# First item's mixing keys and values in and right behind the convolution loop, key banks per item, opening loads in three groups

## Chip, cores and metric

The kernel runs on the eight cores of one Trainium2 chip. Each core has its own five engines (TensorE or PE, VectorE or DVE, ScalarE or ACT, GpSimd or POOL, SyncE or SP) and works alone on its share of the batch. The metric is the device time in microseconds of the slowest core, the median over the runs.

## The reference, cut

A batch of 32 items of 256 tokens by 256 channels goes through four sublayers, each behind a layer norm without weights and with its own residual:

```python
x = x + cross_attention(ln(x), ctx, mask, Wq, bq, Wk, bk, Wv, bv, Wo, bo)   # 16 heads, 77 context rows
x = x + local_ffn(ln(x), wqkv, ..., w1, b1, w2, b2)                         # 2 layers: local attention + gated FFN, window 128
x = x + conv_attention(ln(x), ctx, ..., proj_W, proj_b)                     # 16 heads, causal scores through a 3x3 filter per head
x = x + mixing(ln(x), W_r, W_k, W_v, mu_r, mu_k)

def mixing(x, W_r, W_k, W_v, mu_r, mu_k):
    x_prev = x shifted by one token
    xr = mu_r * x + (1.0 - mu_r) * x_prev
    xk = mu_k * x + (1.0 - mu_k) * x_prev
    r = sigmoid(xr @ W_r.T)
    return r * (square(relu(xk @ W_k.T)) @ W_v.T)
```

The 3x3 filters come, by way of a small network, from the item's context rows.

## The kernel before, in words

**Tiles and steps.** Every core has four items and does them as two steps of `NB` = 2 items (`UNROLL` = 2 steps, written out one behind the other). An item is two token tiles of 128 rows (`NT` = 4 tiles a step), its channels two halves of 128 (`KD` = 2). A product is taken either into tokens (`to_tokens`, L556) or into columns (`to_columns`, L602); each fills one of the eight PSUM banks. `take` (L515) draws the bank from a ring in `RINGS` and waits until the bank's last reader is done. Ring 0 has banks 0 to 5, ring 1 banks 6 and 7, ring 3 banks 2 to 4.

**Order of the work.** Each engine has its own hand-written program (PE from L491, ACT from L1208, DVE from L1562, POOL from L2188, SP from L2319). They wait for each other through semaphores with counted due values (`signal`, `due`, `own`), so the order on an engine is the order in the text. A wait for a group of loads stands for all the loads of the group.

**The opening.** SP issues the loads of x, then the group "cross": identity, Wk, Wv, Wq, bk, bq, head_rows, bv, bo, mask_i, in this order, then "rotary". PE does 9 warm-up products on zeros, waits for the whole group (L506) and then takes the transposes of the normalised tokens (`first_features`, L648), `context_keys` (L622), `first_queries` of the first channel half, `context_values` (L632) and `first_queries` of the second half. ACT scales bq behind its wait for the group (L1213). DVE normalises the tokens, waits for the group, builds the mask's addend (`negm`), copies the features and spreads the keys by head (L1816). POOL waits for the group, adds bo to the tokens and multiplies 24 rotary products before the cross loop. The cross loop (`CROSS`, 16 units) takes scores (L645), maxima and exponentials, transposes and value products.

**The convolution loop.** `CONV` has 32 units, one per item and head; H = 16 belong to the first item. PE's loop runs u from -1 to 34 (L1099 on). In unit u it takes the filter's products of unit u+1 (L1119, with the operand `S4` from POOL, L2302), the transposes of the probabilities of unit u-1 (L1132), and every fourth unit `value_products` of four heads (L1081). Into the second half of the loop the first item's head transposes, projection (u = H+9), layer norm (`moments(5, 0)`, `normalised(5, 0)` at u = H+13) and features (`to_features(8, 0)` at u = H+14) are set. POOL's reciprocal root of this layer norm, `scale(5, 0)` (L2207), stands behind its loop.

**The end of a step.** Behind the loop PE takes the second item's head transposes, its projection (L565), the first item's gates (`mixed_gates(0, 0)`, W_r), some of the next step's first scores, the second item's features, its own keys and the first item's keys (`mixed_keys`, L1173, W_k; one bank for both items per channel half, ring 1), the second item's gates, and then the values of all four token tiles (W_v). `MIXED` (L48) gives the order in which ACT and DVE make the mixing inputs (`mixed`, L1527 and L2147: gates' and keys' input of each item). DVE squares the first channel half of the keys and ACT the second, each for both items at once. The four output tokens (gate times value, plus x, L2185) stand on DVE behind everything else of the step. Sigmoid and Exp on ACT need different tables; the load is put in by the compiler where the function changes (L1223).

## Time and profile before

| what | us |
|---|---|
| three timed runs | 813.1, 805.54, 812.59 |
| their median | 812.59 |
| the profiled execution, its own time | 788.63 |
| span of its slowest core (core 2) | 786.8 |
| spans of the eight cores | 776.9 to 786.8 |
| PE busy in the span | 707.5 (90%) |
| PE weight loads busy | 592.9 (75%) |
| DVE busy | 541.6 (69%) |
| ACT busy | 440.1 (56%) |
| POOL busy | 419.3 (53%) |

The page is that of core 2. Its chain of work that ended last lies on PE for 28% and on DVE for 13% of the span, and its costliest line is the filter's product at L1119 (1024 matmuls, 130.0 us). The busy shares are means over stages with different limits, so the stages are read from the timeline: each row gives a group's start, its busy time, and in brackets the engine's idle time before it with what ended it. The granted clock of PE is given as a share of full speed.

### The profile page before, as it was taken

To read this page: it belongs to the slowest core of one execution; us is meant where nothing else is said; L and a number is where in the kernel's file an instruction comes from. 1 tells how busy PE (TensorE), PEld (TensorE's weight loads), DVE (VectorE), ACT (ScalarE), POOL (GpSimd) and SP (SyncE) were. 2 spreads that over 40 slices of the span, in tenths; PEclk is the share of its full clock that TensorE was granted. 3 is DMA by queue.
4 is the path that set the end of the run, shared out by engine and by line. 5 is a ranking of instruction groups with operands and counts; after the bars stand their busy time and mean duration, and the time that the engine had idled before them with its cause. 6 is when DMAs were issued, how large, how long until landed. Compare 5 with 4: busy or idle time off the path is not lost.

```text
span 786.8 us, 14950 instructions; the slowest of 8 cores (776.9 to 786.8 us)
## 1 busy us (share of the span) xinstructions
PE 707.5 (90%) x5242; PEld 592.9 (75%) x5242; DVE 541.6 (69%) x1653; ACT 440.1 (56%) x993; POOL 419.3 (53%) x459
## 2 busy tenths in 40 slices
PE   5878899978889989999998988999889999999986
PEld 5556688756778868887876666898678988887855
DVE  3797866649746765786668979664876567676745
ACT  1454684424765435666664546946487445676662
POOL 4774652518532645776604846626763238776610
PEclk7999999979999999999999999999999999999979
DMA  7920204031202044995200002000400223754200
GB/s 159 297 54 1 80 2 82 1 85 56 81 2 76 1 135 118 225 222 147 68 1 28 2 0 82 2 1 1 141 2 3 53 81 97 201 150 115 77 1 27
DMA packets 72354, 58.16 MB, mean 74 GB/s; under 512 B 7368, under 2 KB 70232, under 8 KB 72280
## 3 DMA queue, kind: packets, MB, share of 16 engines
q1 hardware_dynamic: 72280, 57.21, 27.5%
q8 instruction: 42, 0.69, 0.3%
q14 instruction: 32, 0.26, 0.1%
HBM read 49.59 MB, written 7.61 MB: 73 GB/s over the span
## 4 chain that ended last, share of the span: by engine, by line
PE 28%; DVE 13%; issue 7%; ACT 5%; POOL 3%; POOLq 0%; DVEq 0%; ACTq 0%
PE bank L1119 9%; PE bank L1132 2%; ACT e_cols L1262 2%; PE bank L565 1%; PE bank L976 1%; DVE h_cols L1923 1%; PE bank L596 1%; PE bank L1095 1%; DVE ss L1912 1%; PE bank L1056 1%; PE bank L1123 1%; PE bank L876 1%; DVE mx L1800 1%; PE bank L722 1%; DVE xn L1741 1%
## 5 line engine op out<-in xcount | busy, mean ns | idle before, releaser
L1119 PE MATMUL bank<-qk_cols,o_cols 128*128 128x129 f32 x1024 | 130.0, 280 | 4.4 <-DVE mx L2116 3.6
L1119 PEld LDWEIGHTS bank<-qk_cols,o_cols 128*128 128x128 f32 x1024 | 120.9, 193 | 9.7 <-issue 4.8
L2302 POOL TENSOR_TENSOR o_cols<-h_cols 128x256 f32<-128x256 f32 x128 | 77.4, 625 | 77.7 <-PE bank L1123 56.2
L1262 ACT ACTIVATE e_cols<-e_cols,mx 128x256 f32<-128x256 f32 (+1 forms) x256 | 107.7, 479 | 11.3 <-DVE mx L1902 9.5
L1268 ACT COPY e_cols<-bank 128x512 f32<-128x512 f32 (+1 forms) x144 | 83.2, 578 | 46.0 <-PE bank L1132 16.9
L2108 DVE TENSOR_TENSOR e_cols<-bank,third 128x512 f32<-128x512 f32 x64 | 44.1, 690 | 44.3 <-ACT third L1500 44.3
L2266 POOL TENSOR_TENSOR h_cols<-h_cols,rotl 128x512 f32<-128x512 f32 x32 | 55.8, 1745 | 32.1 <-DVE h_cols L1923 32.1
L2284 POOL TENSOR_TENSOR h_parts<-h_cols,o_parts 128x256 fp32r<-128x256 f32 x48 | 35.9, 759 | 66.7 <-ACT o_parts L1414 66.5
L484 POOL TENSOR_TENSOR o_cols<-h_cols 128x512 f32<-128x512 f32 x62 | 71.2, 1149 | 0.0
L2207 POOL TENSOR_TENSOR rstd<-rstd,half 128x2 f32<-128x2 f32 x20 | 14.0, 702 | 86.3 <-DVE rstd L1734 86.3
L2220 POOL TENSOR_TENSOR low_w<-raw_w,high_w 128x1408 fp32r<-128x1408 f32 (+1 forms) x16 | 40.3, 2521 | 31.1 <-ACT high_w L1237 31.1
L2069 DVE TENSOR_TENSOR h_cols<-bank,keepT 128x512 f32<-128x512 f32 x64 | 44.0, 689 | 11.9 <-PE bank L1056 8.7
L1499 ACT COPY third<-bank 128x256 f32<-128x256 f32 x64 | 23.8, 372 | 50.6 <-PE bank L1119 49.9
L976 PEld LDWEIGHTS bank<-V,e_cols 128*128 128x128 f32 x384 | 46.4, 191 | 4.5 <-issue 2.7
L976 PE MATMUL bank<-V,e_cols 128*128 128x65 f32 x384 | 49.7, 274 | 0.0
L2116 DVE CUSTOM_DVE_ANT_0 e_cols<-e_cols,bank 128x256 f32<-128x256 f32 x128 | 48.6, 416 | 0.0
L596 PE MATMUL bank<-F_high,low_w 128*128 128x256 f32 x176 | 47.3, 291 | 1.0 <-DVE xin L1600 1.0
L1408 ACT ACTIVATE h_cols<-bank,w_b 128x256 f32<-128x256 f32 (+1 forms) x48 | 22.7, 473 | 43.9 <-PE bank L599 43.7
L596 PE MATMUL bank<-F_high,high_w 128*128 128x256 f32 x176 | 45.7, 281 | 0.0
L1996 DVE SCALAR_TENSOR_TENSOR h_cols<-bank,w_b,h_cols 128x256 f32<-128x256 f32 (+1 forms) x48 | 22.5, 479 | 28.4 <-ACT h_cols L1408 28.3
L1132 PE MATMUL bank<-w_ident,e_cols 128*128 128x128 f32 x256 | 39.3, 276 | 1.6 <-ACT e_cols L1268 1.6
L1928 DVE TENSOR_TENSOR o_cols<-h_cols,rotl 128x512 f32<-128x512 f32 x32 | 39.9, 1246 | 1.1
(294 smaller groups left out, 1899.1 us busy)
## 6 DMA issues: line engine op xcount, KB each, us to landing
qk_cols<-tap_rows SPq DMA_DIRECT2D x64, 260.0 KB, 3.7
raw_qkv<-in_L_ffn_wqkv SPq DMA_DIRECT2D x8, 768.0 KB, 6.3
raw_w<-in_w1p SPq DMA_DIRECT2D x32, 176.0 KB, 5.5
key_parts<-qk_parts SPq DMA_DIRECT2D x16, 256.0 KB, 5.3
qk_parts<-query_parts SPq DMA_DIRECT2D x26, 128.0 KB, 3.2
qk_parts<-key_parts SPq DMA_DIRECT2D x26, 128.0 KB, 3.2
raw_w<-in_w2p SPq DMA_DIRECT2D x24, 128.0 KB, 3.9
raw_wo<-in_L_ffn_wo SPq DMA_DIRECT2D x16, 128.0 KB, 3.3
```

Of the source, the lines that this page charges most:

```text
L484: return op(S4[:, u % DR, 0:4:3].rearrange("p e j q -> p j q e"), kept[:, :, 0:T].rearrange("p j (q e) -> p j q e", e=2), kept[:, :, 2:T + ...
L596: mm(out, w["w1"][:, k, cols], F_high[:, k, bb, 1:T + 1], start=k == 0 and w is LOW, stop=False)
L976: last = mm(zs[h // 4][:, (h % 4) * (HD2 + 1):(h % 4 + 1) * (HD2 + 1)], PT[:, (u - 1) % PR, blk * P:(blk + 1) * P], V2[:, kt, h, :], start ...
L1119: last = mm(b[:, lo:lo + P + 1], S4[:, (u + 1) % DR, n, jt, :], band[:, (u + 1) % BR, n, jt:jt + P + 1][:, ::-1], start=j == 0 and jt == 0 ...
L1132: last = tp(b[:, (jt * 2 + i2) * P:(jt * 2 + i2 + 1) * P], E[:, (u - 1) % ER, i2 * T + jt * P:i2 * T + (jt + 1) * P], ident[:])
L1262: last = f(e, e, ACT.Exp, bias=mx[:, u % ER, g:g + 1], scale=sign)
L1268: copy(PT[0:rows, u % PR, :], bank_of(key)[0:rows, :]).then_inc(probs_turned, 1)
L2069: tt(S0[:, n % SR, :, 1:T + 1], b[:, :].rearrange("p (j i) -> p j i", j=2), keepT[:], ALU.mult).then_inc(s0_ready, 1)
L2108: tt(e, wide(bank_of(("c3m", n))[:, 0:T], [P, 2, T], 1), third[:], ALU.add).then_inc(pq_ready, 1)
L2116: last = v.tensor_tensor_reduce(e[:, i, :], e[:, i, :], bank_of(("c3o", n))[:, i * T:(i + 1) * T], 1.0, HUGE, ALU.add, ALU.min, mx[:, n % ...
L2266: g.tensor_tensor(b4, q4, wide(sines, [P, H2, 2, HD2 // 2], 1), ALU.mult).then_inc(qb_ready, 1)
L2302: last = g.tensor_tensor(S4[:, u % DR, n], after, middle, op)
```

## The change

The opening's group "cross" becomes three groups in this order: "keys" (identity, Wk, bk, head_rows), "queries" (Wq, bq, mask_i) and "values" (bo, Wv, bv). PE waits for each where it first needs it, and takes the context keys first, then four clock-keeping products, features, both halves of the queries, and the context values; the scores wait for the first set of keys only, the value products for the rest. ACT waits for "queries" and POOL for "values". DVE interleaves the key spreads with the features, builds `negm` behind "queries", does the first two score units and copies the context values behind them. POOL's rotary products go in two halves behind the cross loop and into layer 0's FFN.

At the end of a step the first item's keys' input gets a place of its own, `XK` (two tiles of `xn`), and is made inside the loop: normalisation two units earlier (u = H+11), features and POOL's root at u = H+12, ACT's part of the input at H+13, DVE's at H+14. PE takes the first item's keys at u = 32 and 33, its values behind the second item's projection and ahead of the gates. Keys have a bank per item and channel half, and the squares are taken per item. DVE writes the first item's two output tokens ahead of the second item's features, the other two last. The diff, without its unchanged lines:

```diff
@@ -45,7 +45,7 @@
-MIXED = ((1, 0), (0, 1))
+MIXED = ((1,), (0, 1))
@@ -142,15 +142,16 @@
-        ident = weight("ident", [P, P], a["ident"], "cross")
-        for name in ("L0_xattn_Wk", "L0_xattn_Wv", "L0_xattn_Wq"):
-            weight(name, [P, KD, D], kmaj(a[name]), "cross")
-        weight("L0_xattn_bk", [P, KD], a["L0_xattn_bk"], "cross")
-        weight("L0_xattn_bq", [P, KD], a["L0_xattn_bq"], "cross")
-        weight("head_rows", [P, HK], a["head_rows"], "cross")
-        weight("L0_xattn_bv", [P, D], a["L0_xattn_bv"].partition_broadcast(P), "cross")
-        weight("L0_xattn_bo", [P, D], a["L0_xattn_bo"].partition_broadcast(P), "cross")
-        weight("mask_i", [P, 2, C], a["mask_1x1xSxS2_ik0"].rearrange("(k p) n -> p k n", p=P), "cross", I32)
+        ident = weight("ident", [P, P], a["ident"], "keys")
+        weight("L0_xattn_Wk", [P, KD, D], kmaj(a["L0_xattn_Wk"]), "keys")
+        weight("L0_xattn_bk", [P, KD], a["L0_xattn_bk"], "keys")
+        weight("head_rows", [P, HK], a["head_rows"], "keys")
+        weight("L0_xattn_Wq", [P, KD, D], kmaj(a["L0_xattn_Wq"]), "queries")
+        weight("L0_xattn_bq", [P, KD], a["L0_xattn_bq"], "queries")
+        weight("mask_i", [P, 2, C], a["mask_1x1xSxS2_ik0"].rearrange("(k p) n -> p k n", p=P), "queries", I32)
+        weight("L0_xattn_bo", [P, D], a["L0_xattn_bo"].partition_broadcast(P), "values")
+        weight("L0_xattn_Wv", [P, KD, D], kmaj(a["L0_xattn_Wv"]), "values")
+        weight("L0_xattn_bv", [P, D], a["L0_xattn_bv"].partition_broadcast(P), "values")
@@ -288,6 +289,7 @@
+        XK = xn[:, 0:2, :]
@@ -461,8 +463,8 @@
-        ka_part, ka_ready = signal("ka_part"), signal("ka_ready")
-        ka1_part, ka1_ready = signal("ka1_part"), signal("ka1_ready")
+        ka_part, ka_ready = signal("ka_part", NB), signal("ka_ready", NB)
+        ka1_part, ka1_ready = signal("ka1_part", NB), signal("ka1_ready", NB)
@@ -499,9 +501,9 @@
-            for _ in range(9):
+            for _ in range(10):
-            loaded("cross")
+            loaded("keys")
@@ -662,16 +664,18 @@
+                    context_keys(0)
+                    keep_clock(bank[7], 4)
-                    context_keys(0)
+                    loaded("queries")
+                    first_queries(1, 0)
+                    loaded("values")
-                    first_queries(1, 0)
-                if s == 0:
-                    pe.wait_ge(kv1_ready, due(kv1_ready, it, NB))
+                    pe.wait_ge(kv1_ready, due(kv1_ready, it, 0))
@@ -696,6 +700,8 @@
+                        if s == 0 and u == 2:
+                            pe.wait_ge(kv1_ready, due(kv1_ready, it, NB))
@@ -1098,6 +1104,21 @@
+                def mixed_keys(m, bb):
+                    b = take(("kk", m, bb), ((ka_ready, ka1_ready)[m], bb), ring=0 if bb else 3)
+                    for k in range(KD):
+                        rhs = XK[:, k, :] if bb == 0 else XR[:, 0, k, T:2 * T]
+                        last = mm(b[:, 0:T], W["L1_ffn_W_k"][:, k, m * P:(m + 1) * P], rhs, start=k == 0, stop=k == KD - 1)
+                    last.then_inc(full_of(("kk", m, bb)), 1)
+                def mixed_values(bb):
+                    pe.wait_ge(ka_ready, due(ka_ready, it, bb))
+                    pe.wait_ge(ka1_ready, due(ka1_ready, it, bb))
+                    for t in (2 * bb, 2 * bb + 1):
+                        to_tokens(("v4", t), (sg_part, t), W["L1_ffn_W_v"], src=lambda k: KA[:, k, :])
@@ -1122,6 +1143,11 @@
+                    if u >= len(CONV):
+                        if u == len(CONV):
+                            pe.wait_ge(xr_ready, due(xr_ready, it, 0))
+                        if u < len(CONV) + KD:
+                            mixed_keys(u - len(CONV), 0)
@@ -1140,7 +1166,7 @@
-                    if u == H + 14:
+                    if u == H + 12:
@@ -1170,17 +1196,13 @@
-                def mixed_keys(bb, n):
-                    pe.wait_ge(xr_ready, due(xr_ready, it, n))
-                    for m in range(KD):
-                        to_columns(("kk", m), ((ka_ready, ka1_ready)[m], 0), W["L1_ffn_W_k"], m, lambda k, bb: XR[:, 0, k, bb * T:(bb + 1) * T], part=bb, ring=1)
-                mixed_gates(0, 0)
+                mixed_values(0)
+                mixed_gates(0, 1)
@@ -1189,16 +1211,14 @@
-                mixed_keys(0, 1)
-                mixed_keys(1, 2)
+                pe.wait_ge(xr_ready, due(xr_ready, it, 2))
+                for m in range(KD):
+                    mixed_keys(m, 1)
-                pe.wait_ge(ka_ready, due(ka_ready, it, 0))
-                pe.wait_ge(ka1_ready, due(ka1_ready, it, 0))
-                for t in range(NT):
-                    to_tokens(("v4", t), (sg_part, t), W["L1_ffn_W_v"], src=lambda k: KA[:, k, :])
+                mixed_values(1)
@@ -1210,7 +1230,7 @@
-            act.wait_ge(group_in["cross"], 16 * len(loads["cross"]))
+            act.wait_ge(group_in["queries"], 16 * len(loads["queries"]))
@@ -1518,11 +1538,27 @@
-                    if u == H + 14:
+                    if u == H + 12:
+                    if u == H + 13:
+                        act.wait_ge(feat_a, due(feat_a, it, feat_at(8, 0)))
+                        act.wait_ge(feat_v, due(feat_v, it, feat_at(8, 0)))
+                        for k in range(KD):
+                            last = f(XK[:, k, :], F[:, k, 0, 0:T], ACT.Copy, scale=omr[:, 0, k:k + 1])
+                        last.then_inc(xr_part, 1)
+                def keys_squared(bb):
+                    cols = slice(bb * T, (bb + 1) * T)
+                    act.wait_ge(full_of(("kk", 1, bb)), full_at(("kk", 1, bb), it))
+                    f(KA[:, 1, cols], bank_of(("kk", 1, bb))[:, 0:T], ACT.Relu).then_inc(ka1_part, 1)
+                    act.wait_ge(ka1_part, due(ka1_part, it, bb))
+                    f(KA[:, 1, cols], KA[:, 1, cols], ACT.Square).then_inc(ka1_ready, 1)
+                keys_squared(0)
@@ -1552,10 +1588,7 @@
...
+                keys_squared(1)
@@ -1586,8 +1619,6 @@
-            dve.wait_ge(group_in["cross"], 16 * len(loads["cross"]))
-            ts(negm[:], W["mask_i"][:], 0.0, NEG, ALU.is_equal, ALU.mult).then_inc(negm_set, 1)
@@ -1807,14 +1838,15 @@
+                def keys_spread(m, bb):
+                    dve.wait_ge(full_of(("k1",)), full_at(("k1",), it))
+                    return stt(KT1[:, m, bb], wide(bank_of(("k1",))[:, m * 256 + bb * C:m * 256 + (bb + 1) * C], [P, HK, C], 1), W["L0_xattn_bk"][:, m:m + 1],
+                               wide(W["head_rows"][:], [P, HK, C], 2), ALU.add, ALU.mult)
-                    dve.wait_ge(full_of(("k1",)), full_at(("k1",), it))
-                    b = bank_of(("k1",))
-                            last = stt(KT1[:, m, bb], wide(b[:, m * 256 + bb * C:m * 256 + (bb + 1) * C], [P, HK, C], 1), W["L0_xattn_bk"][:, m:m + 1],
-                                       wide(W["head_rows"][:], [P, HK, C], 2), ALU.add, ALU.mult)
+                            last = keys_spread(m, bb)
@@ -1842,11 +1874,20 @@
-                    for bb in range(NB):
-                        first_features(bb)
-                    context_keys()
+                    dve.wait_ge(group_in["keys"], 16 * len(loads["keys"]))
+                    keys_spread(0, 0)
+                    first_features(0)
+                    keys_spread(1, 0)
+                    first_features(1)
+                    keys_spread(0, 1)
+                    keys_spread(1, 1).then_inc(kv1_ready, 1)
+                    dve.wait_ge(group_in["queries"], 16 * len(loads["queries"]))
+                    ts(negm[:], W["mask_i"][:], 0.0, NEG, ALU.is_equal, ALU.mult).then_inc(negm_set, 1)
+                    dve.wait_ge(negm_set, 1)
+                    cross_softmax(0)
+                    cross_softmax(1)
+                    dve.wait_ge(group_in["values"], 16 * len(loads["values"]))
-                    dve.wait_ge(negm_set, 1)
@@ -1859,7 +1900,7 @@
-                    if u < len(CROSS) and (s == 0 or u >= EARLY):
+                    if u < len(CROSS) and u >= (EARLY if s else 2):
@@ -1887,9 +1928,9 @@
-                if s == 0:
-                    dve.wait_ge(rot_set, 1)
+                    if s == 0:
+                        dve.wait_ge(rot_set, l + 1)
@@ -2132,10 +2173,15 @@
-                    if u == H + 13:
+                    if u == H + 11:
+                    if u == H + 12:
+                        features(8, 0)
-                        features(8, 0)
+                        dve.wait_ge(xr_part, due(xr_part, it, 0))
+                        for k in range(KD):
+                            last = stt(XK[:, k, :], F[:, k, 0, 1:T + 1], W["L1_ffn_mu_k"][:, k:k + 1], XK[:, k, :], ALU.mult, ALU.add)
+                        last.then_inc(xr_ready, 1)
@@ -2143,12 +2189,32 @@
+                def keys_squared(bb):
+                    cols = slice(bb * T, (bb + 1) * T)
+                    dve.wait_ge(full_of(("kk", 0, bb)), full_at(("kk", 0, bb), it))
+                    ts(KA[:, 0, cols], bank_of(("kk", 0, bb))[:, 0:T], 0.0, None, ALU.max).then_inc(ka_part, 1)
+                    dve.wait_ge(ka_part, own(ka_part, it))
+                    tt(KA[:, 0, cols], KA[:, 0, cols], KA[:, 0, cols], ALU.mult).then_inc(ka_ready, 1)
+                keys_squared(0)
+                def out_tokens(bb):
+                    for t in (2 * bb, 2 * bb + 1):
+                        dve.wait_ge(sg_ready, due(sg_ready, it, t))
+                        g = sg[:, t % 2, :]
+                        dve.wait_ge(full_of(("v4", t)), full_at(("v4", t), it))
+                        b = bank_of(("v4", t))
+                        tt(g, g, b[:, 0:D], ALU.mult).then_inc(sg_part, 1)
+                        dve.wait_ge(sg_part, own(sg_part, it))
+                        tt(xo[:, t, :], x[:, t, :], g, ALU.add).then_inc(xo_ready, 1)
-                    dve.wait_ge(xr_part, due(xr_part, it, 2 * bb + n))
+                    dve.wait_ge(xr_part, due(xr_part, it, 1 + bb + n))
@@ -2159,7 +2225,7 @@
-                mixed(0, 1)
+                out_tokens(0)
@@ -2168,21 +2234,10 @@
...
+                keys_squared(1)
-                for t in range(NT):
...
+                out_tokens(1)
@@ -2192,12 +2247,12 @@
+            g.memset(V2[:], 1.0).then_inc(ones2_set, 1)
+            g.memset(awz[:], 0.0).then_inc(awz_zero, 1)
-            g.memset(V2[:], 1.0).then_inc(ones2_set, 1)
-            g.memset(awz[:], 0.0).then_inc(awz_zero, 1)
-            pool.wait_ge(group_in["cross"], 16 * len(loads["cross"]))
+            pool.wait_ge(group_in["values"], 16 * len(loads["values"]))
@@ -2228,19 +2283,18 @@
-                if s == 0:
+                def rotary_tables(l):
...
-                    pool.wait_ge(rot_set, 1)
@@ -2251,8 +2305,12 @@
+                if s == 0:
+                    rotary_tables(0)
+                    if s == 0:
+                        pool.wait_ge(rot_set, l + 1)
@@ -2270,6 +2328,8 @@
+                    if s == 0 and l == 0:
+                        rotary_tables(1)
@@ -2308,7 +2368,8 @@
-                scale(5, 0)
+                    if u == H + 12:
+                        scale(5, 0)
@@ -2382,7 +2443,9 @@
-            load("cross")
+            load("keys")
+            load("queries")
+            load("values")
```

## Rows read from the trace of the kernel before

**Rows 1.** Spans and granted clock by core: the two latest cores.

```profile
core 2: 786.8 us, clock 0.975
...
core 4: 786.0 us, clock 0.975
```

**Rows 2.** Timeline of core 2, opening: start, us, engine line op out<-in xcount [idle before <-releaser].

```profile
8.61 3.00 DVE L1585 TENSOR_SCALAR o_cols<-xin,mv,rstd 128x256 f32<-128x256 f32 x4 [1.20 <-POOL rstd L2197]
...
14.86 1.97 PE L655 MATMUL bank<-w_ident,o_cols 128*128 128x128 f32 x8 [6.23 <-DMA w_mask_i<-in_mask_1x1xSxS_ik]
...
18.68 2.98 PE L610 MATMUL bank<-qk_cols,w_L_xattn_Wq 128*128 128x256 f32 x8
...
18.92 3.16 DVE L1816 SCALAR_TENSOR_TENSOR o_cols<-bank,w_L_xattn_bk,w_head_rows 128x616 f32<-128x616 f32 x4 [1.63 <-PE bank L628]
...
23.23 1.89 PE L610 MATMUL bank<-qk_cols,w_L_xattn_Wq 128*128 128x256 f32 x8
...
25.89 3.38 PE L645 MATMUL bank<-o_cols,h_cols 128*128 128x308 f32 x12 [0.78 <-ACT h_cols L1283]
...
63.66 0.58 PE L580 MATMUL bank<-high_qkv,F_high 128*128 128x512 f32 x1
```

**Rows 3.** DMA issues of core 2: count, KB each, median us to landing.

```profile
w_mask_i<-in_mask_1x1xSxS_ik SPq DMA_DIRECT2D x1, 77.0 KB, 8.6
```

**Rows 4.** Windows of core 2, opening: us, busy by engine, clock, DMA share, GB/s.

```profile
16.00:18.00 2.00, 2.00 (x10) 2.00 (x10) 0.85 (x2) 0.37 (x1) 1.72 (x3) 0.50 0.86 193
```

**Rows 5.** Timeline of core 4, opening.

```profile
9.64 3.00 DVE L1585 TENSOR_SCALAR o_cols<-xin,mv,rstd 128x256 f32<-128x256 f32 x4 [1.20 <-POOL rstd L2197]
...
24.85 4.08 PE L645 MATMUL bank<-o_cols,h_cols 128*128 128x308 f32 x12 [0.78 <-ACT h_cols L1283]
...
62.77 0.58 PE L580 MATMUL bank<-high_qkv,F_high 128*128 128x512 f32 x1
```

**Rows 6.** Timeline of core 2, end of step 0 and start of step 1.

```profile
404.99 0.87 DVE L1832 TENSOR_TENSOR qk_cols<-bank,w_L_xattn_bv 77x128 f32<-77x128 f32 x4
...
406.01 1.96 PE L610 MATMUL bank<-qk_cols,w_L_xattn_Wq 128*128 128x256 f32 x8 [0.51 <-DVE qk_cols L1832]
...
424.14 3.62 PE L565 MATMUL bank<-w_L_ffn_W_v,h_cols 128*128 128x256 f32 x16
...
426.41 0.38 ACT L1542 ACTIVATE h_cols<-bank 128x256 f32<-128x256 f32 x1 [2.54 <-DVE y L2185]
...
427.60 1.28 ACT L1223 ACT_TABLE_LOAD   x1
...
431.09 0.63 PE L691 MATMUL bank<-w_ident,e_cols 128*77 128x128 f32 x4 [2.30 <-POOL e_cols L2251]
```

**Rows 7.** Timeline of core 4, end of the last step.

```profile
761.18 1.06 PE L1095 MATMUL bank<-e_cols,h_cols 128*17 128x256 f32 x16 [0.67 <-ACT e_cols L1268]
...
766.00 1.96 PE L565 MATMUL bank<-w_L_xattn_proj_W,F 128*128 128x256 f32 x8 [0.61 <-DVE F L1752]
...
770.66 0.73 DVE L1741 TENSOR_SCALAR xn<-x,mv,rstd 128x256 f32<-128x256 f32 x2 [0.81 <-POOL rstd L2207]
...
772.10 0.42 DVE L1752 COPY F<-bank 128x256 f32<-128x256 f32 x1
...
774.49 1.99 PE L610 MATMUL bank<-qk_cols,w_L_ffn_W_k 128*128 128x256 f32 x8 [0.26 <-DVE qk_cols L2154]
...
782.23 0.42 DVE L2185 TENSOR_TENSOR y<-x,h_cols 128x256 f32<-128x256 f32 x1
```

**Rows 8.** Window and timeline of core 2, same place in the last step.

```profile
758.00:760.00 2.00, 1.36 (x16) 0.50 (x16) 0.00 (x0) 0.58 (x1) 0.00 (x0) 0.54 0.00 0
...
765.14 3.57 PE L565 MATMUL bank<-w_L_xattn_proj_W,F 128*128 128x256 f32 x8 [0.61 <-DVE F L1752]
```

**Rows 9.** Timeline of core 2, second half of the last convolution loop.

```profile
742.33 0.17 DVE L1734 TENSOR_SCALAR rstd<-mv 128x2 f32<-128x2 f32 x1
...
745.96 1.95 PE L1119 MATMUL bank<-qk_cols,o_cols 128*128 128x129 f32 x16
```

30 lines of the change are left out of this document (7 added, 23 removed).

## Prediction

> **What bounds the kernel now.** I read the spans by core first, then the timeline of the latest core from its first instruction, the timeline of both tails, and last the windows for the granted clock. The time is that of the slowest of eight cores, and two cores count here: core 2 with 786.8 us and core 4 with 786.0 us [rows 1]. A saving that only core 2 has ends after 0.8 us.
>
> The reader is to see three places. First, the opening: TensorE (PE) has nothing to do from 8.63 us (14.86 less its 6.23 us of idle time) to 14.86, because one semaphore stands for the whole group of opening loads and the mask lands last [rows 2, 3]. While it then works, its granted clock is 0.50 of full speed, the lower level of 1.2 GHz [rows 4]. The scores begin at 25.89 on core 2 and 24.85 on core 4, and the first product of the local layer follows 37.8 and 37.9 us later [rows 2, 5]. So this distance is nearly fixed, though the clock differs between the cores, and what the scores win the local layer should keep.
>
> Second, the end of step 0: PE ends the value products at 427.76 and starts the next step's transposes at 431.09, idle for 3.3 us [rows 6]. In it ScalarE (ACT) has first waited 2.54 us for the vector engine's (DVE) output tokens before the third gate, then loads the Exp table at 427.60.
>
> Third, the end of the last step, where the chain is: last convolution product, head transposes, projection, normalisation, features, mixing, keys, gates, values, four output tokens, store [rows 7].
>
> **The opening.** The wait for the whole group is replaced by three. The first group (identity, key weights and bias, head rows) is the front of the queue, so I take it to land well before 11 us: the mask, tenth in the group, was issued at 6.2 us and lands 8.6 us later [rows 3]. What ends last next is DVE. Its normalised tokens are ready at 8.61 + 3.00 = 11.61 on core 2 and 12.64 on core 4 [rows 2, 5]. Behind them stand, in the new order, two key spreads (3.16 / 4 = 0.79 each) and two feature copies (0.42 each, the same shape as in rows 7): 2.42 us, so features are ready at 14.03 and 15.06. PE then does two query products and one set of value products. Each takes 1.89 at full clock [rows 2], 5.67 in all: scores at 19.70 on core 2 and 20.73 on core 4, 6.2 and 4.1 us earlier. From this goes one piece: the four copies of the context values now stand on DVE between the second and the third score, where DVE has work without a break, and cost 0.87 [rows 6]. Opening: 5.3 us on core 2, 3.3 on core 4.
>
> The queue on ACT: its bias scaling waits for the second group, and the query features stand behind it. If the mask still landed at 14.8, copies would end at about 15.9 (0.2 and two times 0.42 behind it) in place of 14.03, and the gain would be 1.9 smaller. That is the lower bound for landing; I take the upper one, since three larger loads now stand behind the mask. The third group is waited for by PE before the values (about 17.8), by Pool before the bias addition, and by DVE; even 15 us is early enough. The rotary products (24 on Pool, before the scores) go in two halves to places where Pool waits for DVE or ACT; I cost them at nothing. If that cover were gone, one half would cost about half of what Pool spends on them now, some 2.7 us, estimated from the room between the bias additions and the first scores [rows 2]. The tenth warm-up product and four clock-keeping ones lie before DVE is ready: nothing.
>
> **The convolution loop's second half.** The moments of the first item stay; the normalisation, features and XK come two units earlier, inside the loop. Pool's reciprocal root was behind its last unit and now stands behind unit 28 of 32, ahead of units 29 to 31. It must wait until DVE's variance at 742.50 (742.33 + 0.17); with 0.7 for itself and 2.3 for unit 29 Pool is done at about 745.5, and PE starts that unit's products at 745.96 [rows 9]. So 0.4 us are left: I take nothing, and up to 2.3 us a step if the variance comes later. On PE the four transposes of features 8 move from a stretch where PE waits anyway into one where it doesn't: 0.45 (half of a 1.97 us group of eight at half clock, halved again, [rows 2]). XK's second half (two DVE operations, 0.84) comes behind the last maximum, and the key products behind it hold up the last transposes on PE's queue: another 0.45. So the last value products of the loop come 0.9 later in the last step. In step 0 the key products (some 1.9 us) delay PE too, but they are work taken from behind.
>
> **End of the last step.** The projection starts at 766.00 and takes 1.96 [rows 7]. Behind it, in time in which PE waited for the normalisation (771.39), go two value products (half of 3.62, [rows 6]) and two gates: full until about 771.7. The first half of the output (two tokens, four DVE operations, 1.72) now stands on DVE behind the normalisation and ahead of the second item's feature copy: 771.39 + 1.72 = 773.1, where the copy started at 772.10, so 1.0 later. All that follows moves by this: the second keys from 774.49 to 775.5 [rows 7]. Behind them come gates (1.9) and now two value products in place of four (1.8): the last token then starts 0.9 after the last product and ends about 781.9, against 782.65 before. The gain is 0.75, the loop's loss 0.9: I take nothing, bounds -1.5 and +2.
>
> **End of step 0.** PE does the same products in another order, and its end stays at about 427.7. ACT's wait of 2.54 goes; the table load comes about 1 us earlier, beside the last value products. Late next is DVE with the last token, 0.9 behind PE's end, ahead of the first sums: I take 0.8 us for the step, with 0 and 2.5 (the idle 3.3 less 0.8 for the token) as bounds [rows 6].
>
> Table loads: the keys' square on ACT now comes while the Exp table is in, in place of the Sigmoid one. The row shows 1.28 for a load [rows 6]; none is written for it, and I take zero, with 1.28 a step as the bound. The Trainium skill (ScalarE: Activation LUTs, Table sets: the hidden batching unit) says that cheap functions are in every table set and that calls should be grouped by set; it counts about 2.66 us for a switch, of which this trace shows 1.28 as the load. By its price the bound would be 5.3 us for both steps instead of 2.6.
>
> **Sum.** Core 2: 786.8 - 5.3 - 0.8 = 780.7. Core 4: 786.0 - 3.3 - 0.8 = 781.9. The slowest core gains 786.8 - 781.9 = 4.9 us. The profiled execution took 788.63 (its span and 1.8 around it), so 783.7, a ratio of 0.9938. The three runs shown lie at 805.54 to 813.1, 17 to 24 us above it. The trace doesn't tell why, so I carry the ratio to their median: 812.59 x 0.9938 = **807.5 us**. The range reaches down to the profiled level.
>
> **Rivals.**
> - **A, the step ends close up.** All idle time between the steps closes (2.5 in place of 0.8) and the last tail gains its bound of 1.5: 4.9 + 1.7 + 1.5 = 8.1 us, ratio 0.990, 804.2. For it: PE's 3.3 us without work. Against: DVE's last token is on that path in the new order as well.
> - **B, slower than before: the clock falls in the new idle stretches.** The opening still has one of about 1 us before the queries, and the last step one from 771.7 to 775.5, where the first keys stood before. On core 2 PE was at 0.54 in the window from 758 after a stretch of waiting, and the projection took 3.57 in place of 1.96 [rows 7, 8]. Price: queries twice and values at 2.98 for 1.89 [rows 2], 3.3 us; keys, gates and values at the end, 5.4 us by 3.57 / 1.96, 4.4 more. Sum: -4.9 + 7.7 = +2.8, 815.5. It decides from 4.9 us of such loss. Against: after the 3.3 us between the steps the transposes took 0.63, no longer than others. The Trainium skill (TensorE: Matmul & The Clock Gate, Part 1) says that the lower clock is the default, that activity releases it and that gaps bring it back. By this rule the 3.8 us are a danger; the fall of core 2 agrees, the stretch between the steps does not.
> - **C, Pool's early root holds up the loop.** The 0.4 us don't suffice, and unit 29 waits, 1.5 us a step: 4.9 - 3.0 = 1.9, 810.6.
> - **D, the square reloads a table.** 2.6 us: 4.9 - 2.6 = 2.3, 810.2.
> - That the opening's groups change nothing (the first waits for as long as the whole) would leave 0.8 us; the issue order speaks against it, and I hold it inside C's chance.
>
> **How the numbers follow.** Forecast 0.45, A 0.20, B 0.15, C 0.13, D 0.07. Within 1% of no change (about what a measurement of this kernel can tell) lie the forecast, C, D and most of B. Faster by over 1% is A: 0.20. Slower by over 1% is the part of B in which the loop is late too: 0.09. The rest, 0.71, is same. The range goes from 782 (the forecast at the profiled level, less a part of A) to 815 (B).
>
> **What would show it.** Right: the first score near 20 us, with the wait before the transposes and before the keys ended by DVE and not by a load; the first local product 37.8 to 38.7 behind it; PE's gap between the steps below 3 us; last keys about 1 us later behind the projection. Wrong: a granted clock of 0.5 between 14 and 20 us or behind 771; an idle PE in front of unit 29 with Pool's root ahead of it; a table load before the squares; a wait for the mask or the query load at the first features.

## The result and the profile after

The changed kernel took 811.92 us (median of 6 runs, 800.66 to 813.66), the kernel before 804.12 (6 runs, 789.32 to 813.1). The ratio is 1.0213, interval 1.0163 to 1.0263; it leaves out runs in which one die lagged at a lower clock or that lay over 1.5% above the fastest of their kernel, so it isn't the ratio of the medians (1.0097). Forecast was 0.9938. Two later sets on other chips gave 0.9954 (0.9912 to 0.9997) and 0.9934 (0.9883 to 0.9985) for the same two kernels, so the ratio needs taking apart before a step can be judged.

The page of the changed kernel (its profiled execution took 812.38 us), first its head and engines, then the clock row; and the answer by core, which answers to [rows 1]:

```profile
span 810.6 us, 14989 instructions; the slowest of 8 cores (789.6 to 810.6 us)
...
PE 734.6 (91%) x5252; PEld 615.1 (76%) x5252; DVE 541.9 (67%) x1657; ACT 441.1 (54%) x997; POOL 417.9 (52%) x459
...
PEclk9999998788658898999999999999999999999998
```

```profile
core 1: 810.6 us, clock 0.936
core 2: 797.0 us, clock 0.942
...
core 4: 789.6 us, clock 0.980
core 5: 789.8 us, clock 0.980
```

The windows of core 2 (us, busy by engine, granted clock, DMA share, GB/s) show what such a dip of the clock row is:

```profile
16.00:18.00 2.00, 2.00 (x11) 1.57 (x11) 0.00 (x0) 1.02 (x2) 2.00 (x3) 1.00 0.85 173
18.00:20.00 2.00, 2.00 (x9) 1.45 (x8) 0.00 (x0) 0.21 (x1) 0.01 (x1) 0.85 0.56 81
...
150.00:152.00 2.00, 2.00 (x6) 0.73 (x4) 0.56 (x4) 0.00 (x0) 1.65 (x1) 0.81 0.00 0
...
180.00:182.00 2.00, 2.00 (x11) 1.60 (x10) 1.92 (x4) 1.40 (x6) 0.33 (x1) 1.00 1.02 355
```

For some 160 us the clock stands at 0.81, between the two levels 0.50 (1.2 GHz) and 1.00 (2.4 GHz), broken only by falls to 0.50, the longest from 213 to 237 us on cores 0 and 1. Cores 2, 3, 6 and 7 have this from about 19 to 178 us, cores 0 and 1 from 123 to 282 (the dip in the page's clock row), cores 4 and 5 not at all. The profiled execution of the kernel before had only 15 us of it, on cores 4 and 5; but over all its timed runs it has such stretches too. So I split all core spans (eight in each run) by their mean clock. A core at 0.97 or more had no long stretch; one at 0.925 to 0.955 had one:

| kernel | runs | mean span, clock 0.97 or more (number of spans) | with one stretch | share below 0.97 |
|---|---|---|---|---|
| before | 71 | 783.6 (228) | 793.6 | 0.60 |
| changed | 29 | 787.7 (164) | 800.5 | 0.29: sets 0.75, 0.14, 0.21 |
| opening alone | 14 | 779.7 (70) | 794.9 | 0.38 |
| end of step alone | 10 | 792.0 (18) | 802.2 | 0.78 |
| changed, one line more | 12 | 780.3 (58) | 796.1 | 0.40 |
| opening, the same line | 13 | 775.3 (70) | 790.2 | 0.33 |

At equal clock the change costs 787.7 - 783.6 = 4.1 us, 0.5%. The rest of the 1.0213 comes with the stretches, some 10 to 13 us on a core of these two kernels that has one: in the first set the changed kernel had them on three core spans of four. How many the kernel before had in that set isn't known, as core spans are on record only for its profiled execution.

Where the 4.1 us are, from starts in the timelines of core 5 (clock 0.976 before, 0.980 after):

| stage of core 5 | before | after | difference |
|---|---|---|---|
| start to first score | 24.79 | 19.13 | -5.66 |
| to the first product of the local layer | 37.92 | 38.45 | +0.53 |
| to the first filter product of step 0 | 224.96 | 225.23 | +0.27 |
| loop of step 0, to its last value products | 114.79 | 118.76 | +3.97 |
| to the first transposes of step 1 | 26.65 | 27.26 | +0.61 |
| to the first filter product of step 1 | 217.11 | 217.03 | -0.08 |
| last loop | 110.46 | 114.05 | +3.59 |
| to the end of the span | 28.22 | 29.89 | +1.67 |
| span | 784.9 | 789.8 | +4.9 |

Means over all 16 cores of the changed kernel's two later profiles, against all eight cores before, say the same of the start (-5.4), of both loops (+4.0 each) and of the end (+1.7), but not of the way between the steps (0.0), which is taken up below.

The opening of core 4, which answers to [rows 5] (start, us, engine line op out<-in xcount [idle before <-releaser]):

```profile
10.58 1.38 DVE L1618 TENSOR_SCALAR o_cols<-xin,mv,rstd 128x256 f32<-128x256 f32 x4 [1.20 <-POOL rstd L2254]
...
13.74 0.42 DVE L1854 COPY qk_cols<-bank 128x256 f32<-128x256 f32 x1
...
14.30 3.69 PE L612 MATMUL bank<-qk_cols,w_L_xattn_Wq 128*128 128x256 f32 x16 [1.74 <-DVE qk_cols L1854]
...
17.83 1.89 PE L638 MATMUL bank<-w_L_xattn_Wv,ctxT 128*77 128x256 f32 x8
...
19.56 2.24 PE L647 MATMUL bank<-o_cols,h_cols 128*128 128x308 f32 x8
...
57.99 0.58 PE L582 MATMUL bank<-high_qkv,F_high 128*128 128x512 f32 x1
```

The queries wait for DVE and for no load, at full clock.

The start of the last loop on core 5, first before, then after (PE's timeline):

```profile
649.75 0.44 PE L548 MATMUL bank<-w_ident,xn 128*128 128x128 f32 x2 [0.27 <-DVE e_cols L2108]
...
652.66 1.89 PE L565 MATMUL bank<-w_L_xattn_Wv,F 128*128 128x256 f32 x8
```

```profile
649.42 0.44 PE L550 MATMUL bank<-w_ident,xn 128*128 128x128 f32 x2 [0.78 <-DVE e_cols L2149]
650.36 0.44 PE L550 MATMUL bank<-w_ident,xn 128*128 128x128 f32 x2 [0.51 <-DVE mx L2157]
...
653.96 1.97 PE L567 MATMUL bank<-w_L_xattn_Wv,F 128*128 128x256 f32 x8 [0.53 <-DVE e_cols L2149]
...
748.52 0.44 PE L550 MATMUL bank<-w_ident,xn 128*128 128x128 f32 x2 [0.27 <-DVE e_cols L2149]
749.55 2.02 PE L1140 MATMUL bank<-qk_cols,o_cols 128*128 128x129 f32 x16 [0.60 <-DVE mx L2157]
...
757.55 1.13 PE L1112 MATMUL bank<-xn,w_L_ffn_W_k 128*128 128x256 f32 x4 [0.41 <-DVE xn L2183]
...
759.91 1.06 PE L1101 MATMUL bank<-e_cols,h_cols 128*17 128x256 f32 x16
```

Ahead of 656 us the diff touches nothing in this loop, and yet PE has three waits where it had one. The last four rows are the second half: features' transposes, the filter products behind them, the first keys, the last value products.

The end of the last step on core 4, which answers to [rows 7]: PE's timeline, DVE's, and a window:

```profile
766.86 1.97 PE L567 MATMUL bank<-w_L_xattn_proj_W,F 128*128 128x256 f32 x8 [0.56 <-ACT F L1275]
768.66 1.89 PE L567 MATMUL bank<-w_L_ffn_W_v,h_cols 128*128 128x256 f32 x8
770.38 1.89 PE L567 MATMUL bank<-w_L_ffn_W_r,qk_cols 128*128 128x256 f32 x8
...
776.15 3.78 PE L1112 MATMUL bank<-qk_cols,w_L_ffn_W_k 128*128 128x256 f32 x8 [3.28 <-DVE qk_cols L2220]
779.72 2.96 PE L567 MATMUL bank<-w_L_ffn_W_r,qk_cols 128*128 128x256 f32 x8
```

```profile
773.76 0.42 DVE L1783 COPY F<-bank 128x256 f32<-128x256 f32 x1
775.22 0.88 DVE L2220 SCALAR_TENSOR_TENSOR qk_cols<-F,w_L_ffn_mu_k,qk_cols 128x256 f32<-128x256 f32 x2 [1.03 <-ACT qk_cols L1569]
```

```profile
776.00:778.00 2.00, 1.85 (x4) 1.50 (x5) 0.89 (x3) 0.00 (x0) 0.00 (x0) 0.50 0.00 0
```

PE has nothing for 3.28 us and takes keys and part of the gates at a clock of 0.50.

Between the steps, PE on core 5, which answers to [rows 6]:

```profile
418.04 1.13 PE L1112 MATMUL bank<-qk_cols,w_L_ffn_W_k 128*128 128x256 f32 x4 [1.83 <-DVE qk_cols L2220]
419.73 1.58 PE L1112 MATMUL bank<-qk_cols,w_L_ffn_W_k 128*128 128x256 f32 x4 [0.56 <-DVE mx L1831]
421.10 3.17 PE L567 MATMUL bank<-w_L_ffn_W_r,qk_cols 128*128 128x256 f32 x8
...
428.83 0.63 PE L695 MATMUL bank<-w_ident,e_cols 128*77 128x128 f32 x4 [1.79 <-POOL e_cols L2305]
```

The keys behind the second wait and the gates run partly at 0.50. In the second set of the changed kernel the same two waits stand on core 0, and the clock stays at 1.00:

```profile
416.99 1.13 PE L1112 MATMUL bank<-qk_cols,w_L_ffn_W_k 128*128 128x256 f32 x4 [0.56 <-DVE mx L1831]
417.96 1.89 PE L567 MATMUL bank<-w_L_ffn_W_r,qk_cols 128*128 128x256 f32 x8
```

### The profile page after: what moved, and what is told of

It reads as the page before. It is cut to its first block, busy times and chain, and to the rows that moved or that the text cites. A ratio compares the mean times of both kernels' runs of the same rounds, so it can differ in the third digit from the quotient of the medians.

```text
span 810.6 us, 14989 instructions; the slowest of 8 cores (789.6 to 810.6 us)
## 1 busy us (share of the span) xinstructions
PE 734.6 (91%) x5252; PEld 615.1 (76%) x5252; DVE 541.9 (67%) x1657; ACT 441.1 (54%) x997; POOL 417.9 (52%) x459
## 4 chain that ended last, share of the span: by engine, by line
PE 28%; DVE 11%; issue 7%; ACT 5%; POOL 4%; POOLq 0%; DVEq 0%; ACTq 0%
PE bank L1140 8%; PE bank L567 2%; PE bank L1158 2%; ACT e_cols L1282 2%; PE bank L982 1%; PE bank L598 1%; PE bank L1101 1%; DVE h_cols L1964 1%; PE bank L1062 1%; PE bank L882 1%; PE bank L1112 1%; PE bank L728 1%; DVE e_cols L2149 1%; PE bank L1144 1%; DVE xn L1772 1%
## 5 line engine op out<-in xcount | busy, mean ns | idle before, releaser
L1288 ACT COPY e_cols<-bank 128x512 f32<-128x512 f32 (+1 forms) x144 | 83.4, 579 | 56.0 <-PE bank L966 23.8
L982 PEld LDWEIGHTS bank<-V,e_cols 128*128 128x128 f32 x384 | 51.8, 210 | 5.2 <-issue 3.7
L982 PE MATMUL bank<-V,e_cols 128*128 128x65 f32 x384 | 55.1, 293 | 0.0
L1519 ACT COPY third<-bank 128x256 f32<-128x256 f32 x64 | 23.8, 373 | 57.3 <-PE bank L1140 56.6
L598 PE MATMUL bank<-F_high,low_w 128*128 128x256 f32 x176 | 49.7, 303 | 0.3 <-DVE xin L1631 0.3
L598 PE MATMUL bank<-F_high,high_w 128*128 128x256 f32 x176 | 47.9, 292 | 0.0
L582 PE MATMUL bank<-high_qkv,F_high 128*128 128x512 f32 x96 | 41.7, 434 | 0.0
L1823 DVE RECIPROCAL rz<-bank 128x4 f32<-128x4 f32 (+1 forms) x40 | 7.8, 194 | 50.3 <-PE bank L982 44.6
```

What stands on the lines that cost most here:

```text
L582: mm(b[:, 0:INNER], F_high[:, k, t // 2, cols[k]], w["qkv"][:, k, col:col + INNER], start=k == 0 and w is HIGH, stop=False)
L598: mm(out, w["w1"][:, k, cols], F_high[:, k, bb, 1:T + 1], start=k == 0 and w is LOW, stop=False)
L982: last = mm(zs[h // 4][:, (h % 4) * (HD2 + 1):(h % 4 + 1) * (HD2 + 1)], PT[:, (u - 1) % PR, blk * P:(blk + 1) * P], V2[:, kt, h, :], start ...
L1288: copy(PT[0:rows, u % PR, :], bank_of(key)[0:rows, :]).then_inc(probs_turned, 1)
```

## The experiments

**The halves, and the stretches.** The first theory was that the new opening, in which all cores run PE at full clock without a break, brings the stretches of 0.81. Four kernels tell this apart: the opening alone, the end alone, the opening with PE's break put back, and the opening again later.

```diff
 e1_opening_only, e13_opening_again (the hunks of the opening, from these):
-            loaded("cross")
+            loaded("keys")
...
 e2_end_only, e11_end_again (the hunks of the end, from these):
-MIXED = ((1, 0), (0, 1))
+MIXED = ((1,), (0, 1))
...
 e3_opening_wait (on e1_opening_only):
             loaded("keys")
+            loaded("queries")
+            loaded("values")
```

> The opening in three groups alone; the end of the step as before. Theory L (the opening brings the clock down): PE now works without a break from the start to the scores on all cores at once, and that is what the granted clock of 0.81 follows, which in the changed kernel begins at 18 to 20 us on cores 2, 3, 6 and 7 and lasts to about 177 us. Then the first scores come at 18.5 to 20 us, at least two cores show 0.81 over 100 us or more and a mean clock near 0.94, and the slowest core is 5 to 15 us later than before: ratio 1.006 to 1.02. Theory E (the end of the step is what is longer; the 0.81 came by chance): the opening keeps its 5 us, mean clocks stay at 0.975 to 0.985, ratio 0.993 to 0.996.

> The end of the step alone; the opening as before. Theory L: the granted clock falls to 0.50 between 12 and 18 us as before, and no core shows 0.81 for over 20 us; what is left is the longer loop and end: on core 5, at full clock, +4.0 in the loop of step 0, +0.6 behind it, +3.6 in the last loop, +0.7 at the end, 8.9 us in all, ratio 1.011. Theory E: the same 8.9 us and the 0.81 besides, ratio 1.02 or more.

> The opening alone, but PE waits for all three groups before its first product, so that its break from about 9 to 14 us is there again. Theory L: clock 0.50 in the break as before, no long stretch of 0.81, mean clocks 0.975 to 0.985, first scores at 22 to 25 us, ratio 0.997 to 1.001. If the 0.81 has nothing to do with the opening: as many cores with it as in the run of the opening alone.

Measured: opening alone 1.0086 (1.002 to 1.0152), its core spans without a stretch 780.0; end alone 1.0187 (1.0083 to 1.029), spans 791.2; opening with the wait 1.0114 (1.0053 to 1.0175), spans 786.6. The stretches came in all of them: with the old opening all eight cores of the end's profile stood at 0.81 from 40 to 150 us, and of the kernel before on that chip 0.64 of the core spans had one. The theory fell. At equal clock the halves are clear: the opening gains, the end loses, and they add up (-3.9 + 8.4 = +4.5 by the table's means, 4.1 measured). The one wait costs the opening its gain and more: that gain is in the separate waits.

The changed kernel itself was then run again twice, and the halves once more:

> The changed kernel once more, beside the kernel before on the same chip and beside the three others of this call. If the loss is in the work itself: cores with a mean granted clock of 0.97 or more take 3 to 6 us longer than such cores of the kernel before, cores with one long stretch of 0.81 (mean about 0.945) also 3 to 6 us longer than their like, and the share of cores with such a stretch is about the same (0.64 before). If the change brings the stretches: spans at equal clock are the same and the share is well above 0.64.

> The end of the step alone once more, with the old opening, beside the two others that have the new one and beside the kernel before. Undisturbed cores: 791 us as in its first run, 8 us over before. For the stretches of 0.81: if the old opening is what makes them common on this chip, over half of its core spans show one, as in the kernel before, and under a quarter in the two others; if it is chance, the shares are alike.

> The changed kernel a third time, beside the kernel before on one chip. The work itself: undisturbed cores (mean granted clock 0.97 or more) 787.4 to 787.9 us against 783 to 784, as in its first two runs. The stretches of 0.81: if the changed kernel draws more of them, over 0.7 of its core spans show one, as in its first run (0.75), and the ratio is 1.01 or more; if the first run was the chip's or chance, the share is no larger than that of the kernel before (0.59 to 0.66) and the ratio 0.995 to 1.006.

> The opening alone a second time, on the same chip as the changed kernel. Undisturbed cores 780 us, 3.4 less than before, as in its first run. For the stretches: if the new opening makes them rarer, its share lies with that of the changed kernel and under that of the kernel before; if the changed kernel's share is high and this one's low, it is the new end that draws them.

Measured: changed kernel 0.9954 and 0.9934, spans without a stretch 787.4 and 788.0 both times, share with one 0.14 and 0.21 where the kernel before had 0.59 and 0.53. End alone 1.0138 (1.0043 to 1.0233), spans 792.9, share 0.75. Opening alone 0.984 (0.9774 to 0.9906), spans 779.4, share 0.12. So the work costs the same in every set, and on these chips the kernels with the new opening had fewer stretches, not more. Why the changed kernel had 0.75 in its first set stays open: the same kernel never had it again, but with one line more (the first run of the next experiment) it had 0.71 on the chip of the first halves, so the chip is a rival that no run settles.

**The ring of banks.** `take` draws banks in turn. The first item's two new key products draw twice from ring 3, so in step 1 the ring stands two places further: in the kernel before the first filter products of step 1 took banks 3 and 4, in the changed one 2 and 3, and the features of the second item, drawn as banks 2 and 3 from ring 5, meet banks that DVE still reads. In step 0 both kernels start at banks 4 and 2 and wait as well.

```diff
 e4_after_turn (on the changed kernel), e6_opening_turn (on the opening alone):
+                turn[3] = 1
                 for u in range(-1, len(CONV) + 3):
 e10_after_turn2 (on the changed kernel), e9_opening_turn2 and e14_best_again (on the opening alone):
                 pair_parts(4, ring=4)
+                turn[3] = 2
                 scores(2, ring=3)
```

> The changed kernel with one line more: the turn of ring 3 is set to bank 3 ahead of each convolution loop, as it stood in step 1 of the kernel before. Theory R (the drawn key banks shifted the ring, so the features and values at the start of the loop meet banks that are still read): the waits of 0.78, 0.51 and 0.53 us at the start of the last loop go, the way from the loop's first product to the projection of the first item in it is 1.7 us shorter than in the changed kernel, and in step 0, where both kernels wait 1.4 and 2.0 us, also by about 2 us; 3.5 us in all. Rival: the waits are for DVE's own queue and stay: 0.

> The opening in three groups and the turn of ring 3 set to bank 3 ahead of each convolution loop; the end of the step as before. If both are what the traces show: opening 3.4 us, and the waits of 1.4 and 2.0 us at the start of the loop of step 0 gone (1.5 to 3 us; step 1 stood at bank 3 already), together 5 to 6.5 us less on undisturbed cores, 776.9 to 778.4 against 783.4; ratio about 0.993. Rival: POOL or the loads of the bands end the time won in the loop (waits of 1.1 to 1.4 us for these loads were seen in the run with the turn): 3.4 us, ratio 0.996.

Measured: the waits at the loops' starts went in both (of the changed kernel's 0.78, 0.51 and 0.53 none was left). But the spans without a stretch were 788.0 with the changed kernel, no gain, and 779.7 with the opening alone, also none. The opening's run shows where the time went, ahead of the loop (PE on core 5):

```profile
644.14 1.48 PE L537 MATMUL bank<-w_ident 128*128 128x128 f32 x8 [2.21 <-DVE h_cols L2083]
```

The scores of units 2 and 3 draw from ring 3 just ahead of the line, so it gave the first filter products the bank of these scores, and PE waits there for DVE. Set ahead of these scores:

> The opening in three groups and the turn of ring 3, now set ahead of the draw for the scores of units 2 and 3 (banks 4 and 2, and bank 3 for the first filter products, as step 1 of the kernel before had them by itself); the end of the step as before. In the run that set it behind this draw, the first filter products shared a bank with these scores and waited 2.21 us (step 1) and 2.79 us (step 0) for DVE. Theory R: no such wait, step 1 as in the kernel before (189.8 us from the first local product to the loop, 110.47 us in the loop), the loop of step 0 2 us shorter than the 116.8 us of before; with the opening's 3.4 us it is 5 to 6 us on undisturbed cores, 777 to 778 us against 783; ratio near 0.99 where the stretches of 0.81 are as common as before. Rival: the wait has another cause and moves on again: 780 us.

> The changed kernel with the same line. Theory R: the last loop is 112.3 us (114.05 less the 1.74 lost at its start), without the 2.4 us more ahead of it that the other place of the line cost; the loop of step 0 about 118.5 us in place of 120.6; undisturbed cores 783.5 to 784.5 us in place of 787.4. What stays over the kernel before in the last loop, 1.8 us, is then the features (1.45) and the keys (0.4).

> The opening and the line that sets the turn of ring 3, a second time: undisturbed cores 775 to 778 us, 6 to 8.5 less than before; ratio 0.985 to 0.992 against the kernel before, and faster than the changed kernel by 9 to 12 us at equal clock.

Measured with the changed kernel: 0.9815 (0.9729 to 0.9902); the median of all its twelve runs is 802.44 us against 798.84, as most of them had stretches, so I go by the spans without one: 780.3, 7.4 us less than without the line and 3.3 less than the kernel before. Its last loop takes 112.3 us on all eight cores, and its start on core 2 is that of the kernel before:

```profile
638.94 0.44 PE L550 MATMUL bank<-w_ident,xn 128*128 128x128 f32 x2 [0.27 <-DVE e_cols L2150]
...
641.85 1.89 PE L567 MATMUL bank<-w_L_xattn_Wv,F 128*128 128x256 f32 x8
```

That is the 1.74 us. In step 0 the line takes away the 1.4 and 2.0 us that the kernel before already lost: its loop goes from 120.6 to 117.3 us (means over undisturbed cores). The two loops are 5.0 of the 7.4 us; no run takes the rest apart. Opening and line together: 0.987 (0.9746 to 0.9993) and, on a second chip, 785.39 us against 800.45, ratio 0.9847 (0.9769 to 0.9926); spans without a stretch 775.4 and 775.2. It beats both kernels, by 8.3 and 12.4 us at equal clock.

**Features early, alone.**

```diff
 e8_before_early (on the kernel before)
-                    if u == H + 13:
+                    if u == H + 11:
                         normalised(5, 0, whole_of(x), xn)
-                    if u == H + 14:
+                    if u == H + 12:
                         features(8, 0)
...
+                    if u == H + 12:
+                        scale(5, 0)
```

> The kernel before with one part of the change alone: the first item's normalisation at unit H+11, its features and POOL's root at H+12, inside the loop. Theory F: the features' transposes and their waits (0.27 for DVE's copy, 0.60 for the maximum ahead of the next filter products) are what the loop's second half gained, without the keys: last loop 111.3 to 112.3 us in place of 110.47. Rival K: it is the key products: 110.5 us. Rival C, POOL's root ahead of units 29 to 31: a wait of 0.5 to 1.5 us for POOL ahead of the filter products of unit 29.

Measured on core 0: 111.91 us for the last loop. PE's rows:

```profile
749.03 0.44 PE L548 MATMUL bank<-w_ident,xn 128*128 128x128 f32 x2 [0.27 <-DVE e_cols L2108]
750.07 2.02 PE L1119 MATMUL bank<-qk_cols,o_cols 128*128 128x129 f32 x16 [0.60 <-DVE mx L2116]
```

So 1.45 us are the features (their own 0.87 and these two waits, less what they free behind), and 114.05 - 1.74 - 111.91 = 0.40 are keys and mixing input. No wait names POOL.

**The two output tokens.**

```diff
 e7_after_tokens (on the changed kernel)
-                to_features(8, xn, 1)
+                to_features(8, xn, 1, ring=1)
...
-                out_tokens(0)
                 features(8, 1)
...
                 mixed(1, 1)
+                out_tokens(0)
```

> The changed kernel, but DVE writes the first item's two output tokens behind the second item's mixing inputs, not ahead of its features; for that the features and keys of the second item take their banks from ring 1, and the next step's third and fourth scores come behind these keys. Theory D (the 1.72 us of the two tokens on DVE stand on the way to the keys, and PE's break of 3.28 us there is what lets the clock fall to 0.50 for the keys and gates): last keys 7.6 us behind the projection in place of 9.29, the break near 1.6 us, clock 1.00 on the keys, and from the last value products to the end 18 to 19.5 us in place of 19.8 to 24.5; between the steps 25 to 26.2 us in place of 27.0 to 27.3. Rival: the keys wait for something else and stay at 9.3 us.

Measured: 0.9961 (0.9926 to 0.9996), spans without a stretch 785.8, 1.9 less than the changed kernel. The last keys come 8.45 us behind the projection on core 5, in place of the 9.29 of core 4 in the changed kernel; from the last value products to the end PE took 20.1 to 20.4 us on six cores.

```profile
771.83 2.75 PE L1112 MATMUL bank<-qk_cols,w_L_ffn_W_k 128*128 128x256 f32 x8 [2.43 <-DVE qk_cols L2220]
```

The tokens' place costs 0.84 of the 1.72 us expected. The break is shorter, but the clock still falls. Between the steps it took 27.5 us on core 5, not 25 to 26.2: half of the theory fell. This run also puts later scores of the next step behind these keys, so it doesn't price the tokens alone there.

**POOL's memsets, alone.**

```diff
 e15_before_memsets (on the kernel before)
             g.memset(V1[0:C], 0.0).then_inc(v1_zero, 1)
+            g.memset(V2[:], 1.0).then_inc(ones2_set, 1)
+            g.memset(awz[:], 0.0).then_inc(awz_zero, 1)
             pool.wait_ge(half_set, 1)
```

> The kernel before with one part of the new opening alone: POOL's two memsets (V2 and awz, 1.84 and 0.21 us) stand ahead of its reciprocal root, not behind it. In the kernel before they run from 9.56 to 11.5 us beside DVE's four normalising operations, which take 3.00 us; in the changed kernel POOL is idle there and the same four take 1.38. If it is POOL's work at the same time that slows DVE: 1.38 us here too, on all cores, and no earlier score, since the mask still lands last at 14 to 15 us. If it is something else in the new opening (loads landing in another order): 2.35 to 3.00 us as before.

The memset as it stood in the kernel before (POOL on core 4), beside DVE's four operations from 9.64 on [rows 5]:

```profile
9.56 1.84 POOL L2198 MEMSET V<- 128x2080 f32 x1
```

Measured on all eight cores: 1.38, in place of 3.00 on all eight. POOL, then DVE, on core 2:

```profile
2.60 1.84 POOL L2195 MEMSET V<- 128x2080 f32 x1
...
8.38 1.38 DVE L1585 TENSOR_SCALAR o_cols<-xin,mv,rstd 128x256 f32<-128x256 f32 x4 [1.21 <-POOL rstd L2199]
```

Scores came at 23 to 25 us on seven of the cores, as before: the mask was still last.

## Why the prediction was right and wrong

**The opening, "5.3 us on core 2, 3.3 on core 4": right in mechanism, low in size.** The break ends by DVE and not by a load, as forecast. The first score came at 19.18 and 19.56 us on these cores (19.70 and 20.73 forecast), and the first product of the local layer 5.0 and 4.8 us earlier than before, though core 2 stood at 0.81 from 19 us on. The term that was mis-sized is DVE's normalisation: I took 3.00 from [rows 2, 5], and it is 1.38, since the memsets that lay beside it were moved. As it also began later here (10.06 and 10.58 us, against 8.61 and 9.64), it ended only 0.2 and 0.7 ahead of the forecast; the rest of the scores' lead isn't taken apart. With the context values between the scores the way to the local layer grew by 0.53 on core 5 (0.87 forecast). On cores 4 and 5 no wait of PE in this way names the rotary products or the mask.

**"POOL's root ... 0.4 us are left: I take nothing": right.** Rival C didn't come; the waits in this place name DVE.

**"So the last value products of the loop come 0.9 later in the last step": wrong.** The last loop took 3.59 us longer on core 5. Of this 1.74 is the ring of banks, which no step of mine had: I priced the operations that the diff moves, and not that a draw from a shared ring moves the banks of every later draw. The other 1.85 stand against my 0.9: the features are 1.45 (I had 0.45 for the transposes, none for the two waits around them), keys and input 0.40.

**"In step 0 the key products ... are work taken from behind": wrong.** The loop of step 0 grew by 3.97 us on core 5. PE's rows there have a wait of 0.66 for a load of the taps, new waits of 0.60 and 0.58 for DVE, and the two key products, 1.03 each; no run takes these apart. The way behind the loop gave back 0.57 at most. New waits of 1.83 us (DVE's tokens ahead of its features) and 0.56 (a bank of ring 0 that the next step's maximum still read) stand there, on all 24 cores of the changed kernel's three profiles, where work was taken out. On nine of these cores the clock held at 1.00 behind them, and the way took 26.1 us, against 26.65 on every core before. On the other fifteen it fell to 0.50, and the way took 27.0 to 27.3, as on core 5. So of the 0.8 us that I took for ACT's wait [rows 6], which did go, 0.57 came where the clock held, and a loss elsewhere. And the 3.3 us that I called idle was 2.30, by the bracket of the row itself: four scores of the next step, 1.20 us, lie in between.

**"I take nothing" for the end of the last step: right at full clock, and the clock did not hold.** Last keys 9.5 us behind the projection were forecast, and 9.29 came. On core 3, where the clock held, PE ended 19.82 us behind its last value products, against 20.48 before on core 4: about the gain of 0.75 that I set against the loop's loss. But PE's break is 3.28 us on all eight cores, and on the other seven the keys then ran wholly or partly at 0.50: PE's end came 1.4 to 4.7 us later than on core 3 (22.64 on core 4). In the kernel before three cores of eight lost time here, 22.1 to 23.8 us. This is the second part of rival B; its first, the queries at half clock, did not come. By the rule on idle gaps that I weighed there (the Trainium skill, TensorE: Matmul & The Clock Gate, Part 1) the trace agrees on these seven cores, with 3.28 us of break and then 0.50. It does not on core 3, where the same break left 1.00, nor on the nine cores between the steps.

**Rival D: did not come.** Core 5 has 18 table loads in both kernels; relu and square of the first item's keys stand ahead of the load at 408.39. No switch was added, so nothing hangs on its price. That cheap functions are in every set (the Trainium skill, ScalarE: Activation LUTs, Table sets: the hidden batching unit) agrees: ACT's relu runs here without a load, ahead of the one for Sigmoid in step 0 and behind it at 779.80.

**The sum.** Without long stretches the change costs 4.1 us where 4.9 were to be gained: the opening gave what it should (3.9 by itself), and the end of the step took 8.4 by itself where a gain of 0.8 was put down. "The trace doesn't tell why" of the 17 to 24 us between the profiled execution and the timed runs was the other hole: it did show the level, 15 us at 0.81 on cores 4 and 5, and a long stretch costs 10 us. I carried the ratio over as if both kernels had the same share of them. That the measured 811.92 lies near the forecast 807.5 is luck: the sum had the wrong sign, and the stretches make up the level.

## What to carry to other kernels

Where banks or buffers are drawn in turn, a new draw shifts all later ones: print who gets which bank in both kernels, ahead of any sum, and compare the start of the next loop. Work that is pulled forward pays only if the place it leaves was bound by the same engine; here the end was bound by DVE, and emptying PE gave breaks and, on most cores, a lower clock behind them. And with all cores busy, compare core spans at equal clock before a difference of a percent is read as work.

## What the hardware showed that I had not expected

- The granted clock of 0.81 for some 160 us, in pairs of cores, at places that change from run to run; a core with one stretch takes 10 us more (793.6 against 783.6). The Trainium skill (TensorE: Matmul & The Clock Gate, Part 1) names a peak-current limit that takes a whole die to 13/16 of the clock. The level agrees (0.81); but cores 2 and 3 had it while 0 and 1 of the same die stood at 1.00, and it ended with PE still busy (2.00 of 2.00 us from 176 to 178 us on core 2).
- DVE's normalising operations took 3.00 us for four beside POOL's memsets and 1.38 without them.
- The same two waits of PE, 1.83 and 0.56 us, were followed by a granted clock of 0.50 on fifteen of 24 cores and by 1.00 on nine; the fall cost 0.9 to 1.2 us (26.1 against 27.0 to 27.3).
